# An audio tower on one core: 64-wide stages in four quarters of TensorE, SiLU as one ScalarE function, and fixed first blocks for the experts

**Profiler page.** The page is one execution under the profiler, slowest core; times in us unless marked ns, Lnnn a source line. Parts: engine busy times, 40 slices in busy tenths (PEclk is TensorE's granted clock), DMA queues, the critical chain, the costliest instruction groups (busy, mean ns, idle before and its releaser), DMA issues.

```text
span 258.1 us, 5144 instructions
## 1 busy us (share of the span) xinstructions
PE 236.3 (92%) x1484; PEld 184.8 (72%) x1484; DVE 163.2 (63%) x671; ACT 151.3 (59%) x307; POOL 125.5 (49%) x207
## 2 busy tenths in 40 slices
PE   2486997899999999999999999999999999999991
PEld 0242775678956896688788769878988968778871
DVE  1059699999979889988389873711211265464552
ACT  1134775795898788867673558574555671543350
POOL 8747571841560062028787784512221048877800
PEclk9998899999999999999999999999999999999998
DMA  4758899500000000001112126588775112223211
GB/s 117 179 180 222 252 382 407 231 4 0 0 3 1 3 0 1 4 0 36 37 44 60 40 47 240 159 276 260 277 255 198 61 57 71 49 68 94 60 44 55
DMA packets 22318, 28.87 MB, mean 112 GB/s; under 512 B 5791, under 2 KB 18532, under 8 KB 22292
## 3 DMA queue, kind: packets, MB, share of 16 engines
q1 hardware_dynamic: 16132, 19.02, 23.2%
q0 software_dynamic: 5584, 9.44, 11.9%
q10 hardware_dynamic: 576, 0.10, 0.2%
HBM read 10.28 MB, written 11.98 MB: 86 GB/s over the span
## 4 chain that ended last, share of the span: by engine, by line
PE 62%; POOL 11%; DMA 8%; issue 7%; SPq 6%; DVE 3%; ACT 1%; POOLq 1%; DVEq 0%
PE PS L1110 8%; PE PS L1117 7%; POOL yg L491 7%; PE PS L1143 7%; PE PS L1134 7%; PE PS L1055 5%; PE PS L1037 5%; POOL xs L469 4%; PE PS L949 3%; DMA xt_sb<-in_xt 3%; PE PS L1044 2%; PE PS L1006 2%; PE PS L1007 2%; DMA yg<-ys,pos_y 2%; PE PS L1126 2%
## 5 line engine op out<-in xcount | busy, mean ns | idle before, releaser
L621 ACT ACTIVATE gd<-PS,bias 128x373 f32<-128x373 f32 x64 | 35.8, 571 | 28.0 <-PE PS L1110 26.1
L1117 PEld LDWEIGHTS PS<-w_all,gd 128*125 128x125 f32 x384 | 44.4, 187 | 3.0 <-issue 0.5
L1117 PE MATMUL PS<-w_all,gd 128*125 128x128 f32 x384 | 46.0, 273 | 0.3 <-DVE x_sb L871 0.3
L1110 PE MATMUL PS<-xt_sb,w_all 128*128 128x373 f32 x128 | 45.0, 483 | 0.0
L491 POOL DMA_INDIRECT yg<-ys,pos_y x24 | 29.1, 1214 | 19.6 <-issue 19.6
L444 POOL TENSOR_TENSOR ve<-mv,eps 125x3 f32<-125x3 f32 x32 | 6.2, 194 | 58.4 <-DVE mv L654 58.3
L469 POOL DMA_INDIRECT xs<-xn,pos_x x24 | 28.8, 1198 | 7.6 <-issue 6.9
L1110 PEld LDWEIGHTS PS<-xt_sb,w_all 128*128 128x128 f32 x128 | 22.2, 190 | 13.8 <-issue 4.4
L871 DVE SCALAR_TENSOR_TENSOR x_sb<-PS,comb,x_sb 125x128 f32<-125x128 f32 x84 | 24.2, 344 | 11.4 <-PE PS L1117 9.2
L446 POOL TENSOR_TENSOR rstd<-ve,mhalf 125x3 f32<-125x3 f32 x32 | 27.5, 859 | 2.5
L633 ACT ACTIVATE gb_t<-PS,blk_w 128x256 f32<-128x256 f32 x38 | 15.9, 470 | 18.1 <-PE PS L1134 18.0
(11 more groups left out here) (182 smaller groups left out, 435.5 us busy)
## 6 DMA issues: line engine op xcount, KB each, us to landing
xs<-gd SPq DMA_DIRECT2D x1, 6272.0 KB, 19.0
blk_w<-w_all POOLq DMA_DIRECT2D x19, 321.0 KB, 3.1
blk_x<-xs SPq DMA_DIRECT2D x19, 128.0 KB, 2.4
ys<-yblk SPq DMA_DIRECT2D x19, 128.0 KB, 2.4
xt_sb<-in_xt SPq DMA_DIRECT2D x8, 187.5 KB, 5.1
x_sb<-in_x SPq DMA_DIRECT2D x8, 187.5 KB
out<-ob SPq DMA_DIRECT2D x8, 186.0 KB
w_all<-in_we SPq DMA_DIRECT2D x1, 1024.0 KB
```

Of the source, the lines that this page charges most:

```text
L621: act.activation(gd[:, k % GD, c, 0:TP], of("D1", n)[:, 0:TP], ACT.Gelu, bias=bias128[:, 2 + k % E * HC + c:3 + k % E * HC + c]).then_inc( ...
L1110: pe.matmul(f[:, 0:TP], w_all[:, k % E, c * 128:(c + 1) * 128], x32[:, DENSE[k // E], 0:TP], start=True, stop=True).then_inc(S["D1"], 1)
L1117: last = pe.matmul(f[0:P, j * D:(j + 1) * D], gd[:, n % GD, c, OFF[j]:OFF[j] + P], w_all[:, n % E, H + c * D:H + (c + 1) * D], start=(c == ...
```

**Starting point.**

| what | value |
|---|---|
| time, median of 3 runs (range) | 261.57 us (259.93 to 262.2) |
| profiled execution: its time, its span | 260.27 us, 258.1 us |
| TensorE matmul busy | 236.3 us (92%) |
| VectorE, ScalarE, GpSimd busy | 163.2, 151.3, 125.5 us |
| mean granted TensorE clock | 0.989 of full |
| DMA | 28.87 MB, mean 112 GB/s |

**Computes.**

```python
# x (8, 375, 128); the 64-wide bottleneck stages:
h = silu(conv1d(xt, w_compress, b_compress))          # 128 -> 64
h = silu(conv1d(h, w_main, b_main, padding=1))        # 64 -> 64, three taps
h = conv1d(h, w_expand, b_expand)                     # 64 -> 128
y = layer_norm(h + identity, ...)
ff = gelu(y @ w_ff1.T + b_ff1) @ w_ff2.T + b_ff2      # 128 -> 64 -> 128
y = layer_norm(ff + y, ...)
h = max_pool3(y)                                      # 373 rows left
h = h + attention(_layernorm(h))                      # q, k 128 wide, values = input
# mixture: top 2 of 8 experts, weights from a gate
for e in range(8):
    out += combine[:, e] * (gelu(xf @ we1[e] + be1[e]) @ we2[e] + be2[e])   # 128 -> 256 -> 128
```

**Change tried.** Convolution, expand and feed-forward weights lose their zero padding and stand on both partition halves. a2 and a3 are done for two sequences at once, each matmul on a 64 x 64 quarter of TensorE; for a2 the 375 columns are split into two halves of 192 or 183, of which 192 are computed. a6 puts its two wf2 matmuls on the two row halves. a1 and a2 end in one ScalarE Silu, and VectorE has no part in them. The input loads are reordered.

In the expert stage, block 0 of each expert is always computed: eight blocks with a row known in advance that read w_all directly, and up to 11 more from the table, still 19 in all. Results are stored at the rows their inputs came from, so the gather uses the scatter's positions, and both arrays (15,360 rows each; before, only the 12,544 rows of one) are zeroed. The tile zeros replaces gd as the source. All order lists and bank numbers are new.

```diff
-NBLK = [(2 * T * len(ns) + E * (BLK - 1)) // BLK for ns in GROUPS]
+HP = 64
+HT = HP * NJ
+HROWS = [HP, P - HP]
+TPAD = 2 * HT + 2
+NDYN = [2 * T * len(ns) // BLK for ns in GROUPS]
+NBLK = [E + n for n in NDYN]
...
-        xs = [nc.dram_tensor(f"xs{g}", (SPARE[g] + BLK, D), fp32).ap() for g in range(NG)]
-        ys = [nc.dram_tensor(f"ys{g}", (NBLK[g] * BLK, D), fp32).ap() for g in range(NG)]
+        xs = [nc.dram_tensor(f"xs{g}", (SPARE[g] + BLK * (1 + NDYN[g]), D), fp32).ap() for g in range(NG)]
+        ys = [nc.dram_tensor(f"ys{g}", (SPARE[g] + BLK * (1 + NDYN[g]), D), fp32).ap() for g in range(NG)]
...
                 if name == "lx":
                     if b == 0:
-                        wait(sp, "tab", g + 1)
                         for m in GROUPS[g]:
                             sp.wait_ge(s_sc[m], 16 * NI)
+                    if b == E:
+                        wait(sp, "tab", g + 1)
...
                 if name == "a1":
-                    act.activation(th1[:], f[:, 0:T], ACT.Tanh, bias=bias64[:, 4:5], scale=0.5)
-                    act.activation(z1[:], f[:, 0:T], ACT.Identity, bias=bias64[:, 4:5], scale=0.5)\
-                        .then_inc(S["z1"], 1)
+                    act.activation(hc1[:, n % 2, 1:T + 1], of("a1", n)[:, 0:T], ACT.Silu, bias=bias64[:, 0:1])\
+                        .then_inc(S["hc1"], 1)
...
-                    dve.scalar_tensor_tensor(hc1[:, 1:T + 1], th1[:], 1.0, z1[:], ALU.add, ALU.mult)\
-                        .then_inc(S["hc1"], 1)
...
                     for k in range(3):
-                        last = pe.matmul(f[:, 0:T], wm_p[:, k, :], hc1[:, k:k + T], start=(k == 0), stop=(k == 2))
+                        for i in range(2):
+                            for half in range(2):
+                                last = pe.matmul(fs[i][HALF[half ^ i], 0:HT], wm_d[HALF[i], k, :],
+                                                 hc1[HALF[i], b % 2, half * HT + k:(half + 1) * HT + k],
+                                                 start=(k == 0), stop=(k == 2))
...
-                    for j in range(NJ):
-                        last = pe.matmul(f[0:P, j * D:(j + 1) * D], hc2[:, j, :], we_p[:, s, :],
-                                         start=True, stop=True)
+                    for j in range(NJ):
+                        for i in range(2):
+                            for half in range(2):
+                                m = HROWS[half]
+                                last = pe.matmul(fs[i][half * HP:half * HP + m, j * D:(j + 1) * D],
+                                                 hc2[HALF[half ^ i], n - 1 + i, j, 0:m], we_d[HALF[half ^ i], :],
+                                                 start=True, stop=True)
...
-                        pe.matmul(v, f1[:, b % 2, j * P:(j + 1) * P], wf2_p[:, s, :], start=True, stop=False)
+                            pe.matmul(fs[i][0:P, j * D:(j + 1) * D], f1[HALF[i], b % 2, j * P:(j + 1) * P],
+                                      wf2_d[HALF[i], :], start=True, stop=False)
```

**Effect.** The edit cost 1.9% of the run time.

The changed kernel takes 266.24 us (median of 10 runs, 264.91 to 269.44) against 260.58 us for the kernel before, measured beside it. The ratio is 1.0189 with a 95% interval of 1.0148 to 1.0231; it is taken from the fast runs of both, without the one of 269.44 us, and is not the quotient of the two medians, which is 1.022. That is slower by nearly 2%, where 252.8 us was forecast. The profiled execution has a span of 263.7 us, 5.6 us more than before.

A forecast was written before the change was run, and what follows sets the result against it. The prediction took TensorE as the bound after about 50 us, with a mixed front before it. Gains of 3.7 + 2.6 + 0.5 + 1.5 + 0.5, about 8.8 us, gave 252.8 us, range 247.5 to 258.3 us.

The forecast's parts named there:

- 8.8: Whole kernel: the predicted gain in us, 3.7 + 2.6 + 0.5 + 1.5 + 0.5, leading to 252.8 us.
- The step that failed: After about 50 us TensorE is never free for long, so whatever the front takes off should reach the end.
- the sum: Convolution 3.7, expand 2.6, a6 0.5, idle time 1.5 and expert stage 0.5 us: about 8.8 us.
- The two large terms: Front, on TensorE: overlapping row halves save 3.7 us in the convolutions and 2.6 us in expand.
- The strongest way to the other side: Convolution and expand: neither row halves nor quarters overlap, adding about 13 us, less 3, near 271 us; slower by over 1%: 0.06.
- The feed-forward term: Front, a6: the second feed-forward matmuls, keeping 125-wide weights, were put at 0.5 us gained.
- the rest of the front follow: Front: VectorE loses eight multiplies, half of them 0.82 us, and ScalarE eight passes, so the rest can follow.
- 1.5 us returned from idle time: Front: shorter SiLU and earlier loads may return 1.5 us of the first convolution's 3.69 us wait and other idle time.
- this stage had under 1 us to give: Expert stage: still 19 blocks with the same matmuls, it should give at most about 1 us; 0.5 us was summed.

**Why the prediction was wrong.**

**The main cause.** The forecast was 252.8 us; the kernel took 266.24 us, against 260.58 before. The shortened front leaves TensorE waiting, its granted clock falls to 0.50 from about 24 to 37.6 us and again from about 51.3 to 61.5 us, and the work there, on which the other engines wait in turn, takes nearly twice as long (four like passes 1.52 us instead of 0.85). With 35 matmuls of no use placed in TensorE's waits and nothing else changed, the clock stayed at 1.00 in the front and the kernel took 257.73 us, some 8 us less. With the zeroing of the scatter arrays moved out of the front, the clock was 0.50 at no DMA traffic and the kernel took 265.57 us, so traffic is not the cause. The other part of the miss, some 5 us, is left even with the clock held: the gain is then 3.3 us and not 8.8, because much of the time taken off TensorE's work turns into waits in the front.

**The step that failed** is the one that said that after about 50 us TensorE is never free for long, and that whatever the front takes off should therefore reach the end. Its first half is true: TensorE works 25.00 of the 25 us from 100 us on in both kernels. But it priced the front's work at one clock, and it expected the waits in the front to shrink and not to grow. The kernel before already showed 0.50 in 24 to 26 us, just behind 20 to 24 us in which TensorE had worked 1.57 us (0.45 and 1.12); the page's clock line showed the dip, and it was left out of the sum. The Trainium skill, page "TensorE: Matmul & The Clock Gate", section "What's actually happening", says that a gate lets TensorE run at half rate when it has been idle and at full rate when busy. The trace agrees: 0.50 behind stretches with little work (0.81 us of four, 1.55 us of four), and 1.00 again from 37.6 us on, after TensorE had been busy throughout since 32 us.

**The two large terms were right.** The sum put the 64-wide stages at about half their length. I expected about 0.9 us a pair from the convolution; it fell from 2.16 to 1.21 us, 0.95. I expected 0.65 us a pair from expand; it fell from 1.48 to 0.88, 0.60. So four quarters do run at once. The Trainium skill, page "TensorE: Matmul & The Clock Gate", section "Part 3: Packing small matmuls — row/col tiling", says that small matmuls on different tiles of the array run concurrently; 24 passes of 192 columns in 1.21 us bear that out for quarters. The strongest way to the other side, that quarters would not overlap and the time would be near 271 us, is thus not what happened, though 266.24 us lies nearer to it than to the forecast. That 271 was itself some 2 us too high: 24 passes at 0.157 us and 24 at 0.109 us come to 6.4 us a pair against 3.64 us, which is 11 us more for four pairs and not the 13 us that it used.

**The feed-forward term had the wrong sign.** I put the paired second feed-forward matmuls (a6) at 0.5 us gained, without a row for it. A pair took 2.62 us before (42.88 to 45.50) and takes 3.05 us at full clock (42.66 to 45.71), 0.43 us more, or 1.7 us for four. Four half-height passes start over 0.42 us, 0.105 us each, so they do not overlap; the four full-height passes behind them take 0.63 us instead of 0.44. So what held for the quarters did not hold for these two row halves. The rows, of the changed kernel:

```profile
42.66 0.49 PE L1010 MATMUL PS<-wf_d,f 64*125 64x128 f32 x4
43.08 0.70 PE L1013 MATMUL PS<-ident,xt_sb 128*125 128x128 f32 x4
43.71 0.49 PE L1010 MATMUL PS<-wf_d,f 64*125 64x128 f32 x4
...
45.71 0.49 PE L944 MATMUL PS<-ident,n 125*128 125x125 f32 x3
```

and of the kernel before:

```profile
42.88 0.38 PE L1006 MATMUL PS<-wf_p,f 128*125 128x128 f32 x2
43.10 0.38 PE L1007 MATMUL PS<-ident,xt_sb 128*125 128x128 f32 x2
...
45.50 0.49 PE L949 MATMUL PS<-ident,n 125*128 125x125 f32 x3
```

With one sequence at a time and zero-padded weights put back in this step, beside the 35 useless matmuls, the kernel took 256.92 us instead of 257.73, too little to be certain.

**The freed time of the other engines became waits.** The sum had the rest of the front follow, with 1.5 us returned from idle time. The first convolution no longer waits 3.69 us for weights, and VectorE lost its eight multiplies. But TensorE waits 8.3 us for layer norm results ahead of its transposes where it waited 2.2: the convolutions of all four pairs are done by 20.3 us, and then little is left for it but what the norm chain hands on. The 35 useless matmuls are 70 instructions, and as 16 of them take 2.05 us, I estimate them at 8 to 9 us of the 238.1 us that TensorE is busy in that kernel; so its own work there is 229 to 230 us, 6 to 7 us less than the 236.3 us before, and yet the kernel is only 3.3 us ahead of the kernel before with nine such matmuls (257.73 against 261.01 us), not 8.8.

**What the runs do not settle.** The new compress, convolution and expand stages with their one ScalarE Silu, put alone into the kernel before, gave 265.27 us and a clock of 0.50 from 40 to 50 us, so the loss comes without the new order, feed-forward and expert stages; two added table loads of 1.28 us in that kernel are not separated from them. The expert stage was not run by itself. Between 70 and 230 us TensorE is idle 0.56 us in the kernel before and 0.33 us in the changed one, and behind 230 us 5.8 and 5.3 us, so this stage had under 1 us to give, as forecast. Moving residual inputs and the first reciprocal roots earlier gave 264.48 us, 1 to 2 us less, so at most a small part is due to the new order of the loads.

**What to carry to other kernels.**

Where TensorE's clock falls behind an idle stretch, shortening its work in a stage that waits on other engines can cost more than it saves: before pricing such a change, list the waits that will be left and what work could stand in them. Read the granted clock by stretches of 2 us, not as a mean; 0.953 for the whole span hid some 24 us at half rate. If no useful work can fill the waits, useless matmuls that wait for nothing are a cheap test, and here a cheap remedy as well.

**What the runs showed of the hardware.**

Four quarters overlap, even with 24 instructions in 1.21 us, while two passes on 64 rows each with 125-wide weights did not overlap (four start over 0.42 us), and full-height passes right behind them took 0.157 us each instead of 0.109. Why is not shown. Three VectorE tensor_scalar pieces took 2.91 us instead of 0.86 while GpSimd added three 384-column rows beside them (from 22 us on), in the kernel before too (2.92 us from 21.85). The fall of the clock did not go with DMA load: 0.50 at 0 GB/s and 1.00 at 420 GB/s were both measured.

```profile
22.02 2.91 DVE L675 TENSOR_SCALAR n<-r,mv,rstd 125x128 f32<-125x128 f32 x3 [2.58 <-POOL rstd L463]
28.15 0.86 DVE L675 TENSOR_SCALAR n<-r,mv,rstd 125x128 f32<-125x128 f32 x3
21.95 2.89 POOL L475 TENSOR_TENSOR x_sb<-x_sb,row_be 125x384 f32<-125x384 f32 x3
```

The clock that the profile shows is no sure guide to the first 10 us: it shows 1.00 there in both kernels, and yet four compress passes take 1.52 us at 4.63 and 7.83 us in the changed kernel, as long as four like passes at a clock of 0.50 (27.28 us), and 0.85 us at 14.21 us:

```profile
14.21 0.85 PE L957 MATMUL PS<-xt_sb,wc_p 128*64 128x375 f32 x4
...
27.28 1.52 PE L1003 MATMUL PS<-xt_sb,wf_p 128*64 128x375 f32 x4
```

The first convolution of the kernel before takes 3.91 us where later ones take 2.16.
